# Projecting and rotating one tile of a chunk behind the next chunks' layer norms, in a two-layer transformer kernel

## The diff under test

In chunk 1 (SECOND) TensorE projects the second tile after the first one's rotation, and the last output projection, `project(NC - 1)`, takes the place that this projection had. VectorE multiplies that tile by cosine and sine after the norms instead of before them, TensorE rotates it after the sixteen matmuls of zeros, and ScalarE keeps its high part after the two norms. In that chunk the turning of the next chunk, and its copy back, come one tile earlier. In all chunks the turning is done in two halves of the channels, each with its own copy back. The matmul of the value bias through the output weights (`bias`) moves from the end of `middle` into chunk 2.

```diff
                 def turned(c):
-                    for t in range(CT):
-                        for kk in range(2):
+                    for kk in range(2):
+                        for t in range(CT):
                             last = nc.tensor.transpose(...)
-                    last.then_inc(s_xt_ps, 1)
+                        last.then_inc(s_xt_ps, 1)
...
                 for c in range(NC):
+                    if c == SECOND:
+                        rotate(c, 0)
+                        projected(c, 1)
                     if c + 1 < NC:
                         operand(c + 1)
-                    rotate(c, 0)
+                    if c != SECOND:
+                        rotate(c, 0)
                     if c + 1 < NC:
                         quantised(c + 1)
-                    rotate(c, 1)
+                    if c != SECOND:
+                        rotate(c, 1)
                     projected(c, 2)
 
                     begin(c, 2, 16 if c + 1 < NC else 1)
+                    if c == SECOND:
+                        rotate(c, 1)
+                        turned(c + 1)
                     projected(c, 3)
                     rotate(c, 2)
...
-                    turned(c + 1)
+                    if c != SECOND:
+                        turned(c + 1)
                     rotate(c, 3)
+                    if c + 2 == NC:
+                        bias()
                     values(c + 1, 0)
                     lengths(c)
                     values(c + 1, 1)
                     projected(c + 1, 0)
-                    projected(c + 1, 1)
-                    if c + 3 < NC:
-                        project(c + 3)
+                    if c + 1 == SECOND:
+                        project(NC - 1)
+                    else:
+                        projected(c + 1, 1)
...
                 # scalar
                 def x_turned(c):
-                    act.wait_ge(s_xt_ps, c + 1)
                     if c > 0:
                         act.wait_ge(s_a, NTL * c)
-                    nc.scalar.copy(xT1, ps[:, B:B + 2, :]).then_inc(s_xT1, 1)
+                    for kk in range(2):
+                        act.wait_ge(s_xt_ps, 2 * c + kk + 1)
+                        nc.scalar.copy(xT1[:, kk, :], ps[:, B + kk, :]).then_inc(s_xT1, 1)
...
                     keep_hi(c, 0)
-                    keep_hi(c, 1)
+                    if c != SECOND:
+                        keep_hi(c, 1)
                     keep_mid(c, 0)
...
                     if c + 2 < NC:
                         first_norm(c + 2)
-                    keep_mid(c, 1)
+                    if c == SECOND:
+                        keep_hi(c, 1)
+                    else:
+                        keep_mid(c, 1)
...
+                    if c == SECOND:
+                        x_turned(c + 1)
                     keep_hi(c, 2)
-                    if c + 1 < NC:
+                    if c == SECOND:
+                        keep_mid(c, 1)
+                    if c + 1 < NC and c != SECOND:
                         x_turned(c + 1)
...
                 # vector
                     rotated(c, 0)
-                    rotated(c, 1)
+                    if c != SECOND:
+                        rotated(c, 1)
                     less_hi(c, 0)
                     if c + 1 < NC:
                         norms_of(c + 1)
-                    less_hi(c, 1)
-                    rotated(c, 2)
+                    if c == SECOND:
+                        rotated(c, 1)
+                        rotated(c, 2)
+                        less_hi(c, 1)
+                    else:
+                        less_hi(c, 1)
+                        rotated(c, 2)
                     rotated(c, 3)
```

More of the change, by code:

```diff
@@ L1616, in middle @@
             UNROTATED = (2, 3)
+            SECOND = 1
             def part(c, n, term):
@@ L1645, in project @@
                     pe.wait_ge(s_yst, m + 1)
-                    pe.wait_ge(s_xT1, m - 1)
+                    pe.wait_ge(s_xT1, 2 * (m - 1))
                     project_y(s_proj, B)
@@ L1654, in turned @@
                         pe.wait_ge(s_summed, FIRST + c + 2)
-                    for t in range(CT):
-                        for kk in range(2):
+                    for kk in range(2):
+                        for t in range(CT):
                             last = nc.tensor.transpose(ps[:, B + kk, t * P:(t + 1) * P],
                                                        xres[:, c * CT + t, kk * P:(kk + 1) * P], ident[:, :])
-                    last.then_inc(s_xt_ps, 1)
+                        last.then_inc(s_xt_ps, 1)
                 def values(c, half):
-                    pe.wait_ge(s_xT1, c + 1)
+                    pe.wait_ge(s_xT1, 2 * (c + 1))
                     if c > 0:
@@ L1714, in lengths, with bias @@
                     last.then_inc(s_nps, 1)
+                def bias():
+                    pe.wait_ge(s_wo1, 16)
+                    pe.wait_ge(s_ffn_sum, FIRST + NC)
+                    for g in range(NG // 2):
+                        last = nc.tensor.matmul(ps[:, YF, 0:C], bv1[:, g, :], wo[:, g, :], start=g == 0, stop=g == 1)
+                    last.then_inc(s_bo_ps, 1)
                 bank_free(pe)
```

## What the kernel has to compute

```python
# x: 2 sequences of 1024 tokens, 256 channels, float32
x = _layernorm(x + attn0(x))         # 16 query heads, 4 key groups, norms of q and k, RoPE, causal
x = _layernorm(x + ffn0(x))          # MXFP4 quantised x and weight, one matmul, bias
x = _layernorm(x + attn1(x))         # 16 heads, RoPE, causal softmax, output projection
x = _layernorm(x + moe1(x))          # 8 experts, top 2, and a shared expert

def attn1(x):                        # what the changed stage prepares
    Q, K, V = proj(Wq, bq), proj(Wk, bk), proj(Wv, bv)
    Q = Q * cos + _rotate_half(Q) * sin
    K = K * cos + _rotate_half(K) * sin
    attn = softmax(where(causal, Q @ K.T / sqrt(d), -inf))
    return attn @ V @ Wo.T + bo
```

## Baseline

| what | value |
|---|---|
| median of 3 runs | 799.27 us |
| the profiled execution's own time | 801.4 us |
| its span | 799.7 us |
| PE busy over the span | 740.3 us (93%) |
| DVE busy | 403.0 us (50%) |
| ACT busy | 395.4 us (49%) |
| PE busy, 295 to 322 us (27 us) | 25.32 us, granted clock 0.96 |
| PE busy, 322 to 348 us (26 us) | 22.75 us, granted clock 0.96 |
| DVE rotation of one tile (L1886), two instructions from 307.46 us | 0.75 and 0.74 us |
| ACT copy back of the turned chunk 1 (L1779) at 297.98 us | 1.00 us |
| PE bias through the output weights (L1755) at 375.24 us | 1.13 us |
| PE idle before the next attention's first matmul at 380.30 us | 3.93 us |

### Profiler output for the unedited kernel

One profiled execution on the slowest core, in us unless ns is written; L12 is line 12 of the kernel. 1 busy time (PEld: TensorE's weight loads), 2 busy tenths in 40 slices (PEclk: granted clock), 3 DMA queues, 4 the chain that ended last, 5 costly groups with the idle time before them and its releaser, 6 DMA issues.

```text
span 799.7 us, 10974 instructions
## 1 busy us (share of the span) xinstructions
PE 740.3 (93%) x3831; PEld 331.8 (41%) x3831; DVE 403.0 (50%) x990; ACT 395.4 (49%) x519; POOL 174.6 (22%) x194
## 2 busy tenths in 40 slices
PE   5998889999989789897999999989999999999996
PEld 2546222223323535342222222325366457457355
DVE  1578325334778787965133333365432842642524
ACT  1244768887778152553788888783121121131110
POOL 0002524443232222135143222231200200000000
PEclk9997699999999799989899999999999999999998
DMA  8401242332220000022544445470000000000000
GB/s 270 128 0 25 45 85 43 54 55 36 39 43 2 1 0 14 0 42 42 83 81 81 81 82 83 79 201 1 0 1 1 27 1 0 26 0 0 26 1 27
DMA packets 32260, 36.15 MB, mean 45 GB/s; under 512 B 7940, under 2 KB 20993, under 8 KB 32049
## 3 DMA queue, kind: packets, MB, share of 16 engines
q1 hardware_dynamic: 32201, 35.41, 21.5%
HBM read 12.54 MB, written 2.10 MB: 18 GB/s over the span
## 4 chain that ended last, share of the span: by engine, by line
PE 65%; DVE 13%; SPq 10%; ACT 5%; issue 4%; DMA 2%; POOL 1%; DVEq 0%; ACTq 0%; POOLq 0%
PE ps L2104 16%; PE ps L1301 13%; PE ps L1284 11%; PE ps L2128 9%; ACT probs L1371 3%; SPq L1022 3%; PE ps L1681 3%; SPq L997 2%; SPq L1029 2%; PE ps L398 2%; PE ps L647 1%; DVE raw L1204 1%; PE ps L1668 1%; DVE stats L289 1%; PE ps L671 1%
## 5 line engine op out<-in xcount | busy, mean ns | idle before, releaser
L1371 ACT ACTIVATE probs<-ps 128x1024 f32<-128x1024 f32 (+1 forms) x320 | 275.9, 964 | 62.5 <-PE ps L1284 61.8
L1284 PE MATMUL ps<-ops_mem 99*128 99x512 bf16 (+3 forms) x768 | 164.3, 335 | 13.9 <-issue 6.8
L1301 PE MATMUL ps<-probs,vstat 128*32 128x512 f32 (+3 forms) x1536 | 166.9, 507 | 9.8 <-DVE raw L1204 7.8
L2104 PE MATMUL ps<-ops_mem,parts_mem 128*128 128x512 f32 x320 | 146.1, 602 | 1.2 <-DVE probs L2156 1.2
L1387 POOL TENSOR_SCALAR_AFFINE_SELECT probs<-probs 128x512 f32<-128x512 f32 x128 | 85.2, 666 | 219.0 <-ACT probs L1371 218.3
L1284 PEld LDWEIGHTS ps<-ops_mem 99*128 99x128 bf16 x768 | 57.4, 99 | 164.1 <-ACT probs L1371 87.8
L1204 DVE COPY raw<-ps 128x512 f32<-128x512 f32 x32 | 22.1, 690 | 166.0 <-PE ps L1301 165.8
L2050 ACT ACTIVATE ops_mem<-ps 128x512 f32<-128x512 f32 x40 | 23.9, 597 | 141.4 <-PE ps L2104 141.4
L2104 PEld LDWEIGHTS ps<-ops_mem,parts_mem 128*128 128x128 f32 x320 | 58.4, 190 | 67.9 <-issue 65.2
L2128 PE MATMUL ps<-parts_mem,probs 128*128 128x256 f32 x320 | 70.5, 380 | 0.0
L2128 PEld LDWEIGHTS ps<-parts_mem,probs 128*128 128x128 f32 x320 | 60.3, 190 | 8.4 <-issue 0.5
(11 more groups left out here) (189 smaller groups left out, 727.9 us busy)
## 6 DMA issues: line engine op xcount, KB each, us to landing
ops_mem<-parts_mem SPq DMA_DIRECT2D x276, 64.0 KB
ops_mem<-parts_mem SPq DMA_DIRECT2D x66, 32.0 KB
yT<-in_xT SPq DMA_DIRECT2D x4, 512.0 KB, 8.3
xres<-in_x SPq DMA_DIRECT2D x1, 2048.0 KB, 14.7
out<-ops_mem SPq DMA_DIRECT2D x3, 512.0 KB, 2.9
rope<-in_rope SPq DMA_DIRECT2D x1, 1024.0 KB, 7.1
parts_mem<-in_wg SPq DMA_DIRECT2D x2, 512.0 KB, 5.0
parts_mem<-in_wu SPq DMA_DIRECT2D x2, 512.0 KB, 7.0
```

The costliest lines, as they stand in the source:

```text
L1284: last = nc.tensor.matmul(ps[:, bank, o:o + CH - lo], kT[0:KDIM, buf, h if kh == GH else 0, kt * P:(kt + 1) * P], qT[0:KDIM, buf, h, c * C ...
L1301: last = nc.tensor.matmul(ps[32 * h:32 * h + 32, AV, lo:CH], vstat[:, i % 2, kt, h if kh == GH else 0, :], probs[:, s % PRING, h, 0:CH - l ...
L1371: nc.scalar.activation(o, banks, ACT.Exp, scale=score_scale).then_inc(s_exp, 1)
L2104: last = nc.tensor.matmul(ps[:, 4 + 2 * (e % 2) + m, :], w, xT[:, kk, :], start=kk == 0, stop=kk == 1)
```

## A guess before measuring

No single engine was the limit but a chain through all of them; 0.5 us, about 3.5 us for later quantising and about 1 us for the clock made 5 us on 799.27 us: 804 us, range 798 to 809.

## Timing with the edit

The edit cost 0.94% of the run time.

The changed kernel takes 806.73 us (median of 4 runs, 806.16 to 807.3); the kernel before takes 797.03 us beside it (median of 4 runs, 791.35 to 802.88). The ratio is 1.0094 with a 95% interval of 1.0056 to 1.0132: slower by about 0.9% (the quotient of the two medians would be 1.0122; the four runs of before lie between 791.35 and 802.88 us). The profiled execution took 806.16 us with a span of 804.5 us, 4.8 us more than the span of before. The busy times differ little (PE 743.1 against 740.3 us for the same 3831 matmuls, DVE 404.1 against 403.0 us), so most of the difference has to be looked for in waiting and order.

A forecast was written before the change was run, and what follows sets the result against it.

The forecast's parts named there:

- the time of the removed rotation was idle: Ahead of the norms in chunk 1: about 1.4 us of VectorE rotation is taken from idle time, shortening the path by nothing.
- the norms do not start earlier: Chunk 1: the copy back still precedes keeping the first tile, and its transposes come about 0.5 us later than before.
- quantising begins about 4 us later: Behind the norms: about 1.4 us of VectorE work and 2 to 3 us of waiting precede tile 3's rotation and quantising.
- a forecast 331.7 us: Predicted start of quantising behind the norms, near 331.7 us instead of 327.51 us.
- The wait that the prediction named (keep and residue): Behind the norms: tile 1's keep on ScalarE and its residue stand ahead of tile 3's accumulator; 2 to 3 us waiting.
- the 3.5 us of the forecast: The term for later quantising behind the norms in the forecast's sum, about 3.5 us.
- the lower clock adds 0 to 3 us, about 1 us: TensorE idles some 5 us for tile 1; transposes and the fourth tile's projection may slow, 0 to 3 us, about 1 counted.
- the halves gain 0.4 us in chunk 0: Halved copies back gain about 0.4 us in chunk 0 and lose 0.2 us in chunks 1 and 3.
- the bias costs 0.6 us and gives back 0.4 us: The bias matmul moved forward costs 0.6 us and gives back 0.4 us.

## Review

### Why the prediction was right, and where a step of it missed

**The main cause.** The change made the kernel slower (806.73 against 797.03 us, ratio 1.0094) because the rotation of the second tile of chunk 1 was put behind the norms, on the path to the quantising of chunk 3, while what it left ahead of the norms was idle time. From ScalarE's first norm scaling to that quantising it took 4.23 us before and 8.93 us after. With the tile rotated ahead of the norms again on all engines, and chunk 2 turned and copied back where it was before, the stretch was 4.23 us again and the kernel took 800.97 us, although the tile was still projected late. With the turning by halves and the earlier bias alone it took 798.42 us, a ratio of 1.002 (0.9983 to 1.0057).

**The forecast of 804 us, slower by 5 us.** The direction was right. The median moved by 9.7 us, the ratio by 7.5 us on 797 us; the changed stage in the two profiles by 5.26 us, and their spans by 4.8 us, as the profiles hardly differ outside the stage (it begins at 263.36 us before and at 263.17 us after, and 419.4 and 419.1 us follow it). Against the medians, the profiled execution of before is a slow one (801.4 us where the median is 797.03 us), that of the changed kernel is not (806.16 us against 806.73 us). So the 2.7 to 4.9 us between the spans and the ratio or the medians lie in no row. The kernel before varies from execution to execution, with 788.7 us of span at a granted clock of 0.972 and 799.9 us at 0.952, and the changed kernel's four runs lie at 0.948 to 0.953; what share of that lower clock the change causes is open. In the two profiles the clock differs in the stage alone (263 to 380 us: 0.90 before, 0.85 after); with the halves and the bias alone it was 0.84 there, and the stage took no longer.

**That the time of the removed rotation was idle, so that nothing comes off the path:** right. The residue of a tile is what VectorE leaves when it subtracts the high part that ScalarE keeps. VectorE's wait ahead of the first tile's residue grew from 3.97 to 6.05 us.

**That the norms do not start earlier, with the copy back about 0.5 us later:** right in kind, with 0.75 us in place of 0.5 us. ScalarE keeps its program order, and the copy back of the quantised chunk stands ahead of keeping the first tile; from the reduction of chunk 0's lengths to this copy back it took 5.16 us before and 5.91 us after. The stretch from the lengths of chunk 0 to ScalarE's scaling grew from 16.42 to 17.18 us, 0.76 us; with that order alone it was 17.18 us too.

**That quantising begins about 4 us later, by 1.4 us of VectorE work and 2 to 3 us of waiting for ScalarE's keep and the residue:** this step missed in what ended the wait. Quantising began 4.70 us later against ScalarE's scaling; the start itself, 331.59 us against a forecast 331.7 us, agrees by chance, since the stage had run 1.38 us ahead by the first rotation of chunk 1 (306.08 against 307.46 us). The last wait was TensorE's own queue: rotation of the second tile, transposes of chunk 2, projection of the fourth tile and the opening of its accumulator, 5.91 us in a row. The fourth tile's projection writes the PSUM bank in which the second tile's projection stands until VectorE has rotated it, so it could not run under the norms any more; before, it ran there at 320.29 us. With the fourth tile projected ahead of the transposes the stretch fell from 8.93 to 7.78 us. The wait that the prediction named (keep and residue) ended about 1.2 us earlier. It was the last one when two extra matmuls in TensorE's wait had brought the clock up: the stretch was then 7.77 us, 3.54 us longer than before, close to the 3.5 us of the forecast. So that term had its size and its reason right for the full clock; in the kernel as it ran, at the lower clock, TensorE's queue ended later than this wait.

**That the lower clock adds 0 to 3 us, about 1 us, on the transposes and the fourth tile's projection:** right in size, and only half right in place. The rotation and the transposes ran at the lower clock; the projection behind them took 2.00 us, near the 1.88 us of the full clock. TensorE waited 4.67 us for the second tile, after the sixteen one-row matmuls; rotation and transposes then took 2.08 and 1.91 us, and the granted clock over 322 to 332 us was 0.70, between the two levels of 1.2 and 2.4 GHz. With two extra matmuls in that wait they took 1.12 and 1.04 us, and quantising began 1.16 us earlier. The Trainium skill says in "TensorE: Matmul & The Clock Gate", section "What's actually happening", that the default state is throttled and activity releases the throttle; these two runs agree.

**That the halves gain 0.4 us in chunk 0 and the bias costs 0.6 us and gives back 0.4 us:** half right. The first values of chunk 0 began 2.64 us after the first transposes instead of 3.07 us, 0.43 us as forecast. Not forecast was that their sixteen matmuls also left the lower clock sooner (5.79 against 6.58 us, and 5.13 to 5.91 us in five other runs with the halves); with both, the stretch to the lengths of chunk 0 is 1.19 us shorter. The bias gave nothing back: from the last matmul of the kernel's guard value (L1751 before, L1776 after) to the first scores it took 5.37 us before and 5.39 us after, so the bias had not been on that path. What it costs in its new place can't be told: with the halves and the bias alone the stretch from chunk 1's lengths to the next attention's first scores was 0.43 us longer, and it varies from 40.31 to 44.56 us among the runs.

**What the prediction did not have.** Quantising itself became 0.72 us longer (10.08 to 10.80 us), since GpSimd's subtraction for the late tile now fell onto another instruction of it. It ran from 332.92 to 334.08 us, and a VectorE instruction of 0.18 us that began at 333.05 us took 1.06 us and ended at 334.11 us. Before, GpSimd's subtraction met the instruction ahead of that one, which took 0.34 us in place of 0.18 us. With the tile ahead of the norms again the stretch was 10.09 us.

### What to carry to other kernels

Before work is moved behind a long step, see whether the place that it leaves was on the path: here the engine idled there for 3.97 us, and idled 6.05 us afterwards. Then follow the buffer that the moved work holds: a tile that keeps its PSUM bank across the norms moves every later user of that bank behind them, and the next matmul in the queue is held with it. A queue that gets onto the path brings its clock with it: a rotation and the transposes at the lower clock cost nothing in one order (with the tile ahead of the norms again, quantising after 4.23 us) and 1.16 us in the other.

### What the runs showed of the hardware that was not expected

A small VectorE instruction can wait for a whole GpSimd instruction: `TENSOR_SCALAR` on 128x32 int32 took 1.06 us instead of 0.18 us while a GpSimd `TENSOR_TENSOR` of 1.16 us ran, and ended when that ended. The same pair met in both runs with extra matmuls, and in the run with the fourth tile first it was another one, a `TENSOR_SCALAR` on 128x1024, 1.65 us instead of 0.69 us, with GpSimd's instruction at 2.14 us instead of 1.16 us:

```profile
329.22 2.14 POOL L1873 TENSOR_TENSOR parts_mem<-probs,parts_mem 128x512 bf16<-128x512 f32 x1 [16.50 <-ACT parts_mem L1831]
...
330.26 1.65 DVE L348 TENSOR_SCALAR ops_mem<-xres 128x1024 int32<-128x1024 int32 x1
```

There GpSimd's instruction began inside a VectorE instruction with two inputs (L347, 329.12 to 330.34 us), and L348 ended 0.55 us after it. The Trainium skill, "SBUF — State Buffer", section "Who interferes with whom", says that the port pair which the two engines share is an exclusive lock, and that whoever issues first holds it for the whole instruction; the case of 1.06 us agrees with that.

Sixteen matmuls of one row did not reliably keep TensorE's clock up, although TensorE was not idle between them: the four full matmuls right behind them took 3.54 us in chunk 1 of the kernel before, against 1.88 us for four ahead of the sixteen. The seven traces have 17 places with four full matmuls right behind the sixteen: in 13 they took 3.52 to 3.78 us, in four 1.98 us (as at 320.27 us with the second tile ahead of the norms again). So which clock the next matmuls meet differs from one execution to another.
